# Interleaving consecutive images in a two-layer convolution kernel, with the first layer's row shift moved from VectorE to DMA

### What is the reference?

```python
def _combi_forward(x, conv_w, conv_b, w1r, w1i, w2r, w2i):   # x: (16, 32, 256, 256) float32, M1 = M2 = 32
    dh = concatenate([x[:, :, 1:, :] - x[:, :, :-1, :], zrow], axis=2)
    dw = concatenate([x[:, :, :, 1:] - x[:, :, :, :-1], zcol], axis=3)
    feats = concatenate([x, dh, dw], axis=1)
    diff_out = einsum('bchw,oc->bohw', feats, conv_w) + conv_b[None, :, None, None]
    xf = rfft2(x)
    top = einsum('bixy,ioxy->boxy', xf[:, :, :M1, :M2], w1r + 1j * w1i)
    bot = einsum('bixy,ioxy->boxy', xf[:, :, -M1:, :M2], w2r + 1j * w2i)
    # out_ft is zero outside top and bot
    return diff_out + irfft2(out_ft, s=(H, W))
def _gn(v, G=16, eps=1e-5):                                  # statistics over 2 channels x H x W
    return (v - mean) / sqrt(var + eps)

x = x + _combi_forward(_gn(x), ...)                          # layer 0
x = x + conv3x3(_gn(x), weight) + bias                       # layer 1, padding 1
```

### What was edited?

- The first three chunks of layer 0 of image b+1 run on TensorE after layer 0 of image b, beside the statistics of b, ahead of layer 1 of b. Chunk buffers for the first four chunks (`xe`) and `gi` become double.
- The four inverse transforms are made two images ahead and are placed behind chunks 2, 5, 8 and 11 of layer 1 (`INV`). The two first images' inverse transforms run ahead of the loop.
- The shifted copy `mid[0]` of layer 0 is made by transfers between partitions (`shift`), issued by SyncE in its one program order with loads and stores, and no longer by VectorE. The copy for layer 1 stays on VectorE. `mid[0]` gets another partition order, by which `lw0` loses one dimension.
- In layer 0, TensorE's matmuls that need no `mid[0]` come first in each half chunk.
- Images go through the loop in pairs of bodies, one for each set of buffers; two are peeled at either end.

The core of the diff:

```diff
-PER = NC + IP + NC
+EC = 4
+INV = (2, 5, 8, 11)
...
-        x1 = sb("x1", [P, H // J, W], F32)
+        x1 = sb("x1", [P, GC * (NC - EC), W], F32)
+        xe = [sb(f"xe{i}", [P, GC * EC, W], F32) for i in range(2)]
...
-        gi = sb("gi", [P, H, C], F16)
+        gi = [sb(f"gi{i}", [P, H, C], F16) for i in range(2)]
...
+        def place(par, k, count=1, parts=slice(0, P)):
+            if k < EC:
+                return xe[par][parts, GC * k:GC * (k + count)]
+            return x1[parts, GC * (k - EC):GC * (k - EC + count)]
...
+        def unit(kind, b, k):
+            if kind == "inv":
+                c = k if is_(b, 0) else k - 29 if is_(b, 1) else INV[k] + k - 44
+            elif kind == 0 and k < EC - 1:
+                c = k + 4 if is_(b, 0) else k - 12
+            elif kind == 0:
+                c = k + 8 - (4 if is_(b, B - 1) else 0)
+            else:
+                c = 20 + k if is_(b, B - 1) else 27 + k + (0 if is_(b, B - 2) else sum(i < k for i in INV))
+            return 36 * b + c, 2 * (c % NP)
...
+        def copies(k):
+            slot = k % RING
             g0 = GC * slot
-            r = [(mid[a][0:64, :, g0:g0 + GC, :], win[a][0:64, :, g0:g0 + GC, :])]
+            i = 1 if k == 0 else 0
+            r = [(mid[0][64:96, :, g0 + i:g0 + GC, :], win[0][0:32, :, g0 + i:g0 + GC, :])]
             if slot < RING - 1:
...
+            def load(b, par, m):
+                if m < 2:
+                    wait(sp, xe_in[m], 64 * b)
+                    step_over()
+                    wait(sp, o_st[m], 64 * (4 * (b - 2) + 1))
+                else:
+                    wait(sp, x_in[m % 2], 64 * (3 * b + (m - 2) // 2))
+                    step_over()
+                    wait(sp, o_st[m % 2], 64 * (4 * (b - 1) + m // 2 + 1))
+                start_load(sp, b, par, m)
+            def store(b, par, m):
+                sp.wait_ge(freed, unit(1, b, 2 * m + 1)[0] + 1)
                 step_over()
...
+            def shift(b, k):
+                wait(sp, conv[0], 2 * NC * b + 2 * (k - RING + 1) + 1)
+                step_over()
+                sp.wait_ge(lo_out, made(0, b, k)[0] + 1)
+                for dst, src in copies(k):
+                    sp.dma_start(dst, src).then_inc(mid_in[k % RING], 16)
+            def body(b, par, more, inverts):
+                for k in range(EC + RING - 1, NC):
+                    shift(b, k)
+                    if k == 2 * EC:
+                        load(b, par, NC // 2 - 1)
+                        if inverts:
+                            sp.wait_ge(inv_ps, IP * (b + 2))
+                            load_modes(sp, b + 2)
+                sp.wait_ge(conv[0], 2 * NC * b + 2 * (NC - RING + 1))
+                sp.dma_start(mid[0][64:96, :, 0:1, :], win[0][96:128, :, GR - 1:GR, :]).then_inc(below0, 16)
+                if more:
+                    for k in range(EC):
+                        shift(b + 1, k)
+                for m in range(NC // 2):
+                    store(b, par, m)
+                    if inverts and m in (1, 2):
+                        load(b + 2, par, m - 1)
+                    if more and m > 2:
+                        load(b + 1, 1 - par, m - 1)
+                    if more and m >= 5:
+                        shift(b + 1, m - 1)
+            load(0, 0, 2)
+            load(0, 0, 3)
+            shift(0, 0)
+            shift(0, 1)
+            sp.wait_ge(inv_ps, IP)
+            load_modes(sp, 1)
+            load(0, 0, 4)
+            load(0, 0, 5)
+            shift(0, 2)
+            shift(0, 3)
+            load(0, 0, 6)
+            for k in range(EC, EC + RING - 1):
+                shift(0, k)
+            for m in range(2):
+                load(1, 1, m)
+            turns(sp, body)
             for i in range(2):
-                sp.wait_ge(o_st[i], 16 * J * B * NQD)
+                sp.wait_ge(o_st[i], 64 * 4 * B)
...
+            def body(b, par, more, inverts):
+                for k in range(EC + RING - 1, NC):
+                    low(0, b, k)
+                if more:
+                    for k in range(EC):
+                        low(0, b + 1, k)
+                for k in range(NC):
+                    low(1, b, k)
+                    if more and 12 <= k < 15:
+                        low(0, b + 1, k - 8)
+            for k in range(EC + RING - 1):
+                low(0, 0, k)
+            turns(pool, body)
...
+            def body(b, par, more, inverts):
+                for k in range(EC + RING - 1, NC):
+                    produce(0, b, k, par)
+                if more:
+                    scales(b + 1, 1 - par)
+                    for k in range(EC):
+                        produce(0, b + 1, k, 1 - par)
                 act.wait_ge(mean_out, 2 * b + 2)
                 nc.scalar.activation(sd[:], ps_s[:, 1:2], ACT.Sqrt, bias=eps[:, 0:1], scale=SH ** -2).then_inc(std_out, 1)
-                if not last:
-                    invert(b + 1, 1, (IP + NC + 1) % NP, halves=(1,))
                 act.wait_ge(norm_out, b + 1)
                 for k in range(NC):
-                    produce(1, b, k)
-                    if not last and 2 <= k + 1 < IP:
-                        invert(b + 1, k + 1, (IP + NC + k + 1) % NP)
+                    produce(1, b, k, par)
+                    if inverts and k - 3 in INV:
+                        invert(b + 2, INV.index(k - 3), par)
+                    if more and 12 <= k < 15:
+                        produce(0, b + 1, k - 8, 1 - par)
...
+            def evacuate(a, b, k, par):
+                n, bank = unit(a, b, k)
...
-                dve.wait_ge(lo_out, 2 * NC * b + NC * a + k + 1)
-                for to, of in skews(a, k % RING):
+                at = place(par, k).rearrange("p g w -> p (g w)")
+                nc.vector.scalar_tensor_tensor(
+                    out=at, in0=ps[:, bank:bank + 2, :].rearrange("p a w -> p (a w)"), scalar=q[:, a:a + 1],
+                    in1=at, op0=ALU.mult, op1=ALU.add).then_inc(freed, 1)
+            def row_statistics(b, k, par):
+                dve.wait_ge(freed, unit(0, b, k)[0] + 1)
+                for h in range(2):
+                    last = nc.vector.bn_stats(bs[:, 2 * k + h, :],
+                                              place(par, k)[:, 2 * h:2 * h + 2].rearrange("p g w -> p (g w)"))
+                last.then_inc(bn_out, 1)
...
+            def body(b, par, more, inverts):
+                for k in range(EC - 1, NC):
+                    evacuate(0, b, k, par)
+                    row_statistics(b, k, par)
+                    if inverts and k == 2 * EC:
+                        constant_mode(b + 2)
+                def first_of_next():
+                    if more:
+                        evacuate(0, b + 1, 0, 1 - par)
+                statistics(b, first_of_next)
                 nc.vector.memset(mid[1][64:128, :, 0, :], 0.0).then_inc(edged, 1)
                 for k in range(RING - 1):
-                    skew(1, b, k)
+                    if more and k + 1 < EC - 1:
+                        evacuate(0, b + 1, k + 1, 1 - par)
+                    skew(b, k)
                 for k in range(NC):
-                    evacuate(1, b, k)
+                    evacuate(1, b, k, par)
                     if k + RING - 1 == NC - 1:
                         nc.vector.memset(mid[1][0:64, :, 0, :], 0.0).then_inc(edged, 1)
                     if k + RING - 1 < NC:
-                        skew(1, b, k + RING - 1)
+                        skew(b, k + RING - 1)
+                    if inverts and k in INV:
+                        invert(b + 2, INV.index(k), par)
+                    if more and k < EC - 1:
+                        row_statistics(b + 1, k, 1 - par)
 
             constant_mode(0)
             for i in range(IP):
-                invert(0, i, i % NP)
-            peeled(dve, body)
+                invert(0, i, 0)
+            constant_mode(1)
+            for k in range(EC - 1):
+                evacuate(0, 0, k, 0)
+                row_statistics(0, k, 0)
+            for i in range(IP):
+                invert(1, i, 1)
+            turns(dve, body)
 
...
+            def layer0(b, p, par):
                 k = p // 2
-                bank = bank_of(IP + k) + p % 2
+                n, bank = unit(0, b, k)
+                bank += p % 2
                 if p % 2 == 0:
-                    chunk_ready(0, b, k)
-                    if k >= NP:
-                        pe.wait_ge(x1_out, NC * b + k - NP + 1)
-                    elif isinstance(b, int) and b == 0:
-                        pe.wait_ge(inv_lo, IP - NP + k + 1)
...
-                for wl, xl in ((0, 0), (1, 0), (0, 1)):
-                    for half, buf, gg in ((0, win, g), (1, mid, g + 1)):
-                        for at, count, rhs in moving(0, buf, xl, gg, 0):
-                            nc.tensor.matmul(ps[64 * half:64 * half + 64, bank, W * at:W * (at + count)],
```

(135 more changed lines are left out.)

187 lines of the change are left out of this document (78 added, 109 removed).

### What does the profiler show before the change?

One profiled execution on the slowest core, in us unless ns is written; L12 is line 12 of the kernel. 1 busy time (PEld: TensorE's weight loads), 2 busy tenths in 40 slices (PEclk: granted clock), 3 DMA queues, 4 the chain that ended last, 5 costly groups with the idle time before them and its releaser, 6 DMA issues.

```text
span 3619.8 us, 101141 instructions
## 1 busy us (share of the span) xinstructions
PE 2814.3 (78%) x40520; PEld 1815.1 (50%) x40520; DVE 2808.9 (78%) x5744; ACT 2141.7 (59%) x2593; POOL 1632.6 (45%) x648
## 2 busy tenths in 40 slices
PE   3777777733258988889898988889898978989897
PEld 3666666632225454535455453535445453545445
DVE  7999999935387868687877868687787868687785
ACT  5888888858645554555555465455555455555554
POOL 4777777710133443434343443434343343434343
PEclk9777777765579999899999999999999989999998
DMA  6666666537552553708163452808264361807344
GB/s 198 201 202 201 203 204 201 179 66 137 102 105 71 124 129 66 177 18 193 34 161 87 108 142 53 189 11 188 53 142 110 85 159 36 193 20 174 77 112 95
DMA packets 491650, 452.86 MB, mean 125 GB/s; under 512 B 45142, under 2 KB 488918, under 8 KB 491223
## 3 DMA queue, kind: packets, MB, share of 16 engines
q1 hardware_dynamic: 491222, 446.36, 49.7%
HBM read 294.73 MB, written 142.61 MB: 121 GB/s over the span
## 4 chain that ended last, share of the span: by engine, by line
issue 33%; POOL 23%; PE 9%; DVE 5%; ACT 1%; POOLq 0%; DVEq 0%; ACTq 0%
POOL im_win L833 23%; PE ps L1082 6%; DVE im_mid L939 2%; DVE im_x L921 1%; PE ps L1047 1%; PE ps L1053 1%; DVE im_bs L926 1%; PE ps L1059 1%; ACT im_gi L866 0%; ACT im_hn L857 0%; POOLq L832 0%; DVE im_gi L903 0%; ACT im_win L860 0%; PE ps L1103 0%; DVE im_x L930 0%
## 5 line engine op out<-in xcount | busy, mean ns | idle before, releaser
L833 POOL TENSOR_TENSOR im_win<-im_hn,im_win 128x1024 f16<-128x1024 f32 (+1 forms) x512 | 1082.2, 2115 | 1512.7 <-ACT im_win L860 1512.7
L1082 PE MATMUL ps<-im_mid,im_lw 128*32 128x512 f16 x9792 | 1044.1, 375 | 224.4 <-DVE im_mid L939 224.4
L1082 PE MATMUL ps<-im_win,im_lw 128*32 128x512 f16 x9216 | 1038.1, 389 | 0.0
L1082 PEld LDWEIGHTS ps<-im_mid,im_lw 128*32 128x32 f16 x9792 | 707.0, 98 | 551.4 <-issue 237.0
L939 DVE COPY im_mid<-im_win 64x2080 f16<-64x2080 f16 (+2 forms) x1152 | 840.5, 739 | 15.3 <-POOL im_win L833 5.8
L258 POOL TENSOR_TENSOR sp_lo<-sp_xt,sp_hi 128x2048 f16<-128x2048 f32 x128 | 522.3, 4080 | 222.4 <-DVE sp_hi L411 184.2
L930 DVE SCALAR_TENSOR_TENSOR im_x<-ps,im_q,im_x 128x1024 f32<-128x1024 f32 x256 | 328.7, 1284 | 365.0 <-PE ps L1082 364.5
L851 ACT ACTIVATE im_hn<-im_x,im_scc 128x1024 f32<-128x1024 f32 x256 | 318.0, 1242 | 475.6 <-PE ps L1059 436.3
L857 ACT ACTIVATE im_hn<-im_x,im_sc 128x1024 f32<-128x1024 f32 x256 | 318.6, 1244 | 448.4 <-PE ps L1082 434.9
L860 ACT CAST im_win<-im_hn 128x1024 f16<-128x1024 f32 (+1 forms) x512 | 537.1, 1049 | 16.3
L1047 PE MATMUL ps<-im_win,im_lw 128*64 128x512 f16 x1536 | 442.8, 398 | 94.2 <-DVE im_mid L939 58.2
(11 more groups left out here) (124 smaller groups left out, 3462.5 us busy)
## 6 DMA issues: line engine op xcount, KB each, us to landing
sp_xt<-in_x_dram SPq DMA_DIRECT2D x128, 1024.0 KB, 5.8
im_x<-in_x_dram SPq DMA_DIRECT2D x512, 256.0 KB, 5.3
out_dram<-im_x SPq DMA_DIRECT2D x512, 256.0 KB, 4.7
modes<-sp_xi SPq DMA_DIRECT2D x256, 32.0 KB, 4.1
modes_scratch<-mx_g SPq DMA_DIRECT2D x16, 512.0 KB, 8.8
im_gm<-modes_scratch SPq DMA_DIRECT2D x32, 256.0 KB, 4.7
mx_w<-in_L_conv_w1r_dram SPq DMA_DIRECT2D x8, 512.0 KB, 5.8
mx_w<-in_L_conv_w1i_dram SPq DMA_DIRECT2D x8, 512.0 KB, 7.9
```

Of the source, the lines that this page charges most:

```text
L833: nc.gpsimd.tensor_tensor(win[a][:, 1, g0:g0 + GC, X0:X0 + W + 1 - a], hn[n % 2][:, :, 0:W + 1 - a], win[a][:, 0, g0:g0 + GC, X0:X0 + W + ...
L1082: last = nc.tensor.matmul(ps[32 * j:32 * j + 32, bank, W * at:W * (at + count)], lw1[:, wl, j, dx, :], rhs, start=(dx == wl == xl == at == 0),
```

### How fast was the old version?

| what | value |
|---|---|
| time, median of three runs | 3625.75 us |
| profiled execution: time / span | 3621.61 us / 3619.8 us |
| busy over the span: PE / DVE / ACT / POOL | 78% / 78% / 59% / 45% |
| stretch 1420:3620 us (images): PE / DVE / ACT / POOL busy | 1889.56 / 1692.65 / 1152.86 / 915.33 us |
| same stretch: granted TensorE clock, DMA share, DMA rate | 0.94, 0.47, 108 GB/s |
| chain that ended last, largest shares | issue 33%, POOL 23%, PE 9%, DVE 5% |

### What was expected?

The prediction took VectorE in layer 0 and the empty pipeline at layer changes to bound the image stage: 32.4 - 17.6 + 3 = 18 us an image, 288 us for 16 images, giving 3340 us, range 3240 to 3460.

### What happened to the run time?

The kernel now needs 0.64% more time.

The changed kernel takes 3650.30 us, median of five runs, against 3627.43 us of the kernel before beside it: ratio 1.0064, 95% interval 1.0049 to 1.0079. It is slower, by 23 us.

A forecast was written before the change was run, and what follows sets the result against it.

The forecast's parts named there:

- sum of what remains of the gaps: Between layers and images: of 32.4 us, 17.6 us remain; with 3 us from layer 0, 18 us an image gained.
- 7.6 us of inverse transforms: Part of the 32.4 us that remains: the inverse transforms, still on TensorE, now within layer 1.
- term 5: Either of two remainders of about 5 us: layer 1's first chunk after the statistics, and late shifts starting layer 0.
- term 3: Layer 0: about 3 us an image gained by a pace of 3.7 us a chunk.
- Drained pipeline, 32.4 us an image to be gained from: At changes of layer and image: 27.0 + 5.4 = 32.4 us an image of empty pipeline.
- Layer 0 at 3.7 us a chunk without the copy: Layer 0: VectorE left 2.52 us a chunk; TensorE or the ring of four chunks then sets 3.7 us, by estimate.
- No new wait in layer 1: Layer 1: the sum counted only 7.6 us of inverse transforms there and no added wait.
- About 5 us for late shifts at the start of layer 0: Start of layer 0: about 5 us remain, as the last early shifts stand behind the last stores in SyncE's order.
- About 5 us to refill after the statistics: Before layer 1: about 5 us remain in which its first chunk is made after the statistics.
- Nothing for the prologue: Ahead of the loop: the prediction had no term for a longer start.
- The way in which it would end slower: Layer 0: shifts queue behind large loads and stores, 5.5 us a chunk, 25 us an image lost, some 3740 us.
- Chance 0.07: Whole kernel: the chance given to ending slower, against 0.91 for faster and 0.02 for within 0.2%.

### Why was the prediction wrong?

Forecast was 3340 us, faster by about 18 us an image; measured were 3650.3 us, 0.64% slower (interval 0.49% to 0.79%). The main cause: the interleaved work made in-order streams (ScalarE, SyncE and the transfers behind it) wait at new places. Filling the gaps between the layers and the images saved 13.2 us an image, new waits took 13.3 us of it back, and a prologue 27.8 us longer came on top.

The step of the prediction that failed is its sum of what remains of the gaps: 7.6 us of inverse transforms, about 5 us behind the statistics and about 5 us at the start of layer 0 for late shifts, the transfers that make the row-shifted copy, with no term for layer 1. Of the 18 us an image that did not come, 6.1 us are a new wait in layer 1 (term: nothing), 4.6 us at the start of layer 0 (9.6 us, term 5), 4.3 us behind the statistics (9.3 us, term 5), 2.4 us on the way to the next image (term: nothing) and 0.6 us the pace of layer 0 (2.4 us to be gained, term 3). Two runs isolate 4.9 us of the first (ScalarE's order changed) and 5.3 us of the 9.6 of the second (the copy back on VectorE, which paid them back elsewhere). The other terms are read from the trace, and what share of them another order would recover stays open.

- **Drained pipeline, 32.4 us an image to be gained from: right in kind.** Above TensorE's pace of 3.93 us a chunk and 7.6 us of inverse transforms, the gaps between the layers and the images fell from 18.9 + 6.0 to 9.3 + 2.4 us (the second almost wholly because the loop ends less often, as told at the end). The inverse transforms within layer 1 cost 7.7 us of TensorE and no wait of it, as forecast.
- **Layer 0 at 3.7 us a chunk without the copy: mis-sized.** In quiet stretches it runs at 3.93 us, with TensorE busy 31.00 of 31.00 us at the granted clock 1.00, its level of 2.4 GHz. Before, layer 0 took 61.37 us for 15 steps, so 2.4 us was all that could be gained there. The 3.7 us were worked out from no row; the trace of before had TensorE busy for 58.20 of 60.00 us of a layer 0 at the same clock (2183:2243 us), so VectorE was not alone in setting its pace.
- **No new wait in layer 1, a term put at nothing without a reason: the largest miss.** Layer 1 grew from 59.87 to 73.57 us, by 6.1 us more than the inverse transforms. ScalarE, in order, normalised the next image's chunk 4 between chunks 12 and 13 of layer 1, and waited 6.5 us there for a load that SyncE issues only behind the store of chunks 6 and 7. Moving 2 MB of other loads out of layer 1 changed nothing in it (73.06 us); moving the three normalisations behind layer 1 gave 68.64 us and 3575.3 us in all, ratio 0.9862 to the kernel before. This is the largest single cause that a run isolates: 4.9 us an image, some 75 us of the 310 us by which the forecast was off.
- **About 5 us for late shifts at the start of layer 0: too small.** Chunks 3 to 7 stood 7.9 us above pace, and 1.7 us more came behind them. By the tile view of the changed kernel a shift lands 2.4 us (median) after its issue in quiet layer 0 (2240:2270 us), and never in under 5.1 us while the last stores and loads are in flight (2215:2236 us). The loaded stretch comes first, then the quiet one:

```profile
DMA to landing us min/median/max: 5.1/6.6/7.3
```

```profile
DMA to landing us min/median/max: 1.9/2.4/4.4
```

  With the shift back on VectorE that stretch took 18.30 us instead of 23.61, and 6.1 us were lost elsewhere on VectorE. With the shift issued ahead of the store, the wait moved by two chunks and 1.5 us an image were gained. Two 1 MB loads put among the shifts of quiet layer 0 cost 5.1 us there. All three agree that a shift pays for the large transfers ahead of it. How much of it is late issue by SyncE and how much the full transfer engines was not separated: the DMA share was 1.11 at 236 GB/s in 2214:2237 us, against 0.46 at 100 GB/s in the quiet stretch. A part is slower matmuls behind the waits: TensorE waited 2.8 and 3.9 us for two shifts there. The granted clock was 1.00 ahead of the first wait (2214:2218 us) and 0.50, its level of 1.2 GHz, behind the second (2230:2234 us), and layer 0's matmuls from `mid` took 631 ns (median of 2215:2236 us) against 379 ns in the quiet stretch. The Trainium skill, "DMA: Bandwidth & Descriptors", section "Queues, rings and completion order", says that each DMA engine takes the descriptors of a ring in ring order; the two landing times above agree, and do not tell this from engines that are merely full.
- **About 5 us to refill after the statistics: 9.3 us.** TensorE waits 5.0 us there for VectorE's copies into `mid` (2276:2297 us). Two copies take 3.18 us, against 1.40 us for two in layer 0 before; GpSimd works through the stretch. In the whole trace of the changed kernel, each of the 254 copies of this size beside which GpSimd does nothing takes 0.63 to 0.70 us, and the 33 beside which GpSimd subtracts all along (98% of their time or more) take 2.47 us (median). The Trainium skill, "SBUF — State Buffer", section "SBUF: two separate sides", says that GpSimd and VectorE in a mode that uses two ports share a port pair, which one instruction holds alone. The longer copies agree; no run here shows in which mode they ran, or what the refill takes without them.
- **Nothing for the prologue: wrong by 27.8 us.** The fourth chunk of image 0 is added at 1092.88 us, before at 1065.10 us. VectorE waits 10.45 us for the modes of the second image, which puts off the first addition by only 1.1 us against before. Then it waits 12.01 us for a chunk whose shift stands behind 2 MB of loads; by the third chunk 10.2 us more are lost. The second image's inverse transforms (9.93 us on VectorE) have nothing beside them, and 16.5 us more are lost by the fourth. With, among other edits, the first four shifts put ahead of the loads and the use of the second image's modes behind the third chunk, it was 1078.60 us, 14.3 us of it gone.
- **The way in which it would end slower** was named as shifts behind large loads and stores, at 5.5 us a chunk throughout layer 0. The mechanism was there, but only for four chunks an image. Chance 0.07 was too low, because no other in-order stream was followed to its next wait.

### What carries over to other kernels?

When work of the next unit is put between instructions of this one, follow each in-order engine to what its new instruction waits for: a few microseconds of waiting there hold everything behind it, and a load's issue time counts, not only the bandwidth. A transfer on the path of the compute, put into the queue that carries bulk loads and stores, costs its landing time under load (here 6.6 us), not that of the quiet stretch (2.4 us). And corrections of order do not add: the shift ahead of the store and the three normalisations behind layer 1 each helped alone, and took 3623.65 us together, with the prologue mended as well, where the second alone took 3575.3 us.

### What did the runs show of the hardware?

The hardware loop's end costs TensorE an empty stretch that the profile shows as "issue". PE's waits over 2370:2380 us of the changed kernel, where a body of two images ends:

```profile
PE ps L1147 <- issue: 3.6, 1, 3.6
```

In the kernel before it was 3.8 us (2333:2350 us), where the loop ends behind each image. With two images to a loop body every second one goes without. By VectorE's additions, the step from layer 1 to the next image took 9.1 to 10.3 us at the five loop ends among images 2 to 13 and 3.9 us at the seven others, so nearly the whole fall of its mean from 9.93 to 6.32 us lies where no loop ends; the prediction had not counted the loop's end.

It was worth nothing here. Chunks 3 to 7 of the next image took 17.4 to 21.8 us behind a loop end and 25.1 to 26.8 us elsewhere, so that step and chunks together come to about 30 us either way: it seems that the late shifts, and not the loop's end, set the time there. With the shift back on VectorE chunks 3 to 7 took 18.3 us in every image, and the step to the next image took 9.6 to 10.2 us at a loop end and 3.9 us elsewhere, so that there the loop's end cost some 6 us.
